# The routed slots of two mixture-of-experts stages walked by a hardware loop, with one slot more

## The diff under test

The number of slots goes from 39 to 40, so that slots and the 16 shared tiles together are a multiple of four. The walk over the routed slots has its first 8 steps as straight code, then a loop of 8 passes with 4 steps each (a register holds the pass), then 3 steps of straight code; it is the same on PE, ScalarE and VectorE. Inside the loop the values of the waits, the column of the gate scale and the place of the owners are computed from the register. The PE loads the owners at the start of every fourth step: those of the three slots behind, of this one and the next, five where it loaded four. GpSimd's and SyncE's programs stay straight code, with one slot more.

```diff
--- before.py
+++ after.py
@@ -41,7 +41,7 @@
 E, HID, TOPK = 8, 224, 2
 EE = E + 1
 HH = HID // 2
-SLOTS = TOPK * S // P + E - 1
+SLOTS = TOPK * S // P + E
 
 GT = 8
 TOP = 8
@@ -1884,7 +1884,6 @@
     DEEP = 4
     CHUNK = 4
     BEHIND = 7
-    AHEAD = 4
     COUNT_AFTER, INVERT_AFTER = 3, (11, 12)
     with Phase(nc, tag) as phase:
         sb, sem = phase.sb, phase.sem
@@ -1954,10 +1953,15 @@
         totals = bank[6][:, NT * E:2 * NT * E].rearrange("p (t e) -> p t e", e=E)
         slots = bank[7][:, 0:2 * SLOTS].rearrange("p (a j) -> p a j", a=2)
 
-        def routed_walk(step):
-
-            for like in range(NT, ALL + 3):
-                step(like // 4, like % 4, like)
+        def routed_walk(eng, step):
+
+            for n in range(8):
+                step(NT // 4 + n // 4, n % 4, NT + n)
+            with eng.Fori(NT // 4 + 2, ALL // 4) as i:
+                for n in range(4):
+                    step(i, n, NT + 8 + n)
+            for n in range(3):
+                step(ALL // 4, n, ALL + n)
 
         def there(like, lag, first=0, last=ALL):
             return first <= like - lag < last
@@ -1991,7 +1995,7 @@
                 sp.dma_start(rows.rearrange("(t p) d -> p t d", p=P), xn[:]).then_inc(rows_stored, 16)
 
                 for n in range(DEEP):
-                    sp.wait_ge(stored[n], len(range(n, SLOTS, DEEP)) * 16)
+                    sp.wait_ge(stored[n], SLOTS // DEEP * 16)
                 for n in range(NT // CHUNK):
                     for m in range(TOPK):
                         first = m * S + n * CHUNK * P
@@ -2010,16 +2014,16 @@
             def _(pe):
                 owners = {}
 
-                def know(first):
-
-                    if first == NT:
-                        pe.wait_ge(owners_known, 1)
-                    last = min(first + AHEAD, ALL)
-                    _, values = nc.values_load_multi_w_load_instructions(
-                        owner[0:1, first - NT:last - NT], engines=(mybir.EngineType.PE,), min_val=0, max_val=E - 1)
-                    for like in [like for like in owners if like < first - 3]:
-                        del owners[like]
-                    owners.update(zip(range(first, last), values))
+                def know(i, like):
+
+                    first, last = max(like - 3, NT), min(like + 2, ALL - 1)
+                    if first <= last:
+                        one = i * 4 + (first - like) - NT
+                        at = slice(one, one + last + 1 - first) if isinstance(one, int) else bass.ds(one, last + 1 - first)
+                        _, values = nc.values_load_multi_w_load_instructions(
+                            owner[0:1, at], engines=(mybir.EngineType.PE,), min_val=0, max_val=E - 1)
+                        owners.clear()
+                        owners.update(zip(range(first, last + 1), values))
 
                 def count():
                     pe.wait_ge(chosen_done, 1)
@@ -2083,12 +2087,15 @@
                         flip(i, n, tile)
                     if there(like, 1):
                         up(n + 1, tile - 1, like - 1)
-                    if like in range(NT, ALL, AHEAD):
-                        know(like)
                     if there(like, 2):
                         turn(n, tile - 2)
                     if there(like, 3):
                         down(n + 1, tile - 3, like - 3)
+
+                def routed_step(i, n, like):
+                    if n == 0:
+                        know(i, like)
+                    step(i, n, like)
 
                 pe.sem_inc(xs_done, 2)
                 pe.sem_inc(up_done, 2)
@@ -2101,7 +2108,8 @@
                     for m in range(TOPK):
                         if tile == INVERT_AFTER[m]:
                             invert(m)
-                routed_walk(step)
+                pe.wait_ge(owners_known, 1)
+                routed_walk(pe, routed_step)
 
             @block.scalar
             def _(act):
@@ -2119,8 +2127,10 @@
                         act.wait_ge(h_done, tile - 1 + 1)
                         if like - 1 < NT:
                             scale = 1.0
+                        elif isinstance(i, int):
+                            scale = found[:, 1, tile - 1 - NT:tile - NT]
                         else:
-                            scale = found[:, 1, tile - 1 - NT:tile - NT]
+                            scale = found[:, 1, bass.ds(tile - 1 - NT, 1)]
                         nc.scalar.activation(silu[(n + 1) % 2][:], up_bank[(n + 1) % 2][:, 0:HID],
                                              ACT.Silu, scale=scale).then_inc(silu_done, 1)
                     if there(like, 2):
@@ -2134,7 +2144,7 @@
                 for tile in range(NT):
                     step(tile // 4, tile % 4, tile)
                 act.wait_ge(slots_known, 2)
-                routed_walk(step)
+                routed_walk(act, step)
 
             @block.vector
             def _(dve):
@@ -2152,7 +2162,7 @@
                             nc.vector.tensor_tensor(h[(n + 1) % 2][:], up_bank[(n + 1) % 2][:, HID:2 * HID],
                                                     silu[(n + 1) % 2][:], ALU.mult).then_inc(h_done, 1)
                         else:
-                            at = slice(tile - 1 - NT, tile - NT)
+                            at = slice(tile - 1 - NT, tile - NT) if isinstance(i, int) else bass.ds(tile - 1 - NT, 1)
                             nc.vector.scalar_tensor_tensor(out=h[(n + 1) % 2][:], in0=up_bank[(n + 1) % 2][:, HID:2 * HID],
                                                            scalar=found[:, 1, at], in1=silu[(n + 1) % 2][:],
                                                            op0=ALU.mult, op1=ALU.mult).then_inc(h_done, 1)
@@ -2165,7 +2175,7 @@
                     if shared:
                         nc.vector.tensor_tensor(x[:, tile, :], x[:, tile, :], y, ALU.add).then_inc(y_taken, 1)
                     else:
-                        if i > NT // 4:
+                        if not isinstance(i, int) or i > NT // 4:
                             dve.wait_ge(stored[n], (i - NT // 4) * 16)
                         nc.vector.tensor_copy(rows_out[n][:], y).then_inc(y_taken, 1)
 
@@ -2304,7 +2314,7 @@
                 scalar(target[:], unfilled[:], -1.0, None, ALU.add).then_inc(slots_known, 1)
                 shared(14)
                 shared(15)
-                routed_walk(tile_step)
+                routed_walk(dve, tile_step)
                 for n in range(NT // CHUNK):
                     here = x[:, n * CHUNK:(n + 1) * CHUNK, :]
                     dve.wait_ge(loaded[n], TOPK * 16)
```

## The program it belongs to

```python
def reference(...):
...
    def _L0_ffn_ref(x, gate_w, w1, w2, w3, sw1, sw2, sw3, expert_bias):
...
        xf = x.reshape(T, dim)
        scores = jax.nn.softmax((xf @ gate_w).astype(jnp.float32), axis=-1)
        _, sel = jax.lax.top_k(scores + expert_bias[None, :], TOPK)
        top_scores = jnp.take_along_axis(scores, sel, axis=1)
        flat_sel = sel.reshape(-1)
        counts = jnp.bincount(flat_sel, length=E).astype(jnp.int32)
        order = jnp.argsort(flat_sel, stable=True)
        top_scores_sorted = top_scores.reshape(-1)[order]
        token_idx = order // TOPK
        routed_in = xf[token_idx] * top_scores_sorted[:, None]
        h = jax.nn.silu(jax.lax.ragged_dot(routed_in, w1, counts)) * jax.lax.ragged_dot(routed_in, w3, counts)
        routed_out = jax.lax.ragged_dot(h, w2, counts)
        out = jax.nn.silu(xf @ sw1) * (xf @ sw3) @ sw2
        out = out.at[token_idx].add(routed_out)
        return out.reshape(bs, slen, dim)
    x = L0_attn_a_hidden_states
    x = x + _L0_attn_a_ref(_layernorm(x, axis=-1), ...)
    x = x + _L0_ffn_ref(_layernorm(x, axis=-1), ...)
    x = x + _L0_attn_b_ref(_layernorm(x, axis=-1), ...)
    x = x + _L0_ffn_ref(_layernorm(x, axis=-1), ...)
    return x
```

## The kernel as it stood

| | us |
|---|---|
| median of the timed runs | 2739.52 (2726.18 to 2739.81) |
| the profiled execution's own time | 2739.52 |
| its span from first to last instruction | 2737.7 |
| PE matmuls busy | 2317.6 (85%) |
| VectorE busy | 1787.5 (65%) |
| ScalarE busy | 1675.1 (61%) |
| GpSimd busy | 705.5 (26%) |

### Profiler output for the unedited kernel

One profiled execution on the slowest core, in us unless ns is written; L12 is line 12 of the kernel. 1 busy time (PEld: TensorE's weight loads), 2 busy tenths in 40 slices (PEclk: granted clock), 3 DMA queues, 4 the chain that ended last, 5 costly groups with the idle time before them and its releaser, 6 DMA issues. The chain is left out here.

```text
span 2737.7 us, 41796 instructions
## 1 busy us (share of the span) xinstructions
PE 2317.6 (85%) x12536; PEld 1559.1 (57%) x12536; DVE 1787.5 (65%) x3722; ACT 1675.1 (61%) x3045; POOL 705.5 (26%) x970
## 2 busy tenths in 40 slices
PE   5856595558999899999999997995639999998995
PEld 2533363247878777777878885663314444434663
DVE  4798788875777677767767776524248778733523
ACT  2679587946777777777678765232307777763232
POOL 0205421533322422243225322163100000000163
PEclk9978797879999999999999998998759999976998
DMA  1011101141000000000001001323460303000124
GB/s 48 0 39 56 68 0 46 54 149 47 17 13 13 25 16 17 9 29 17 13 9 32 9 1 48 91 85 114 155 84 1 48 1 48 1 1 4 46 85 143
DMA packets 78069, 115.24 MB, mean 42 GB/s; under 512 B 24594, under 2 KB 52082, under 8 KB 74866
## 3 DMA queue, kind: packets, MB, share of 16 engines
q1 hardware_dynamic: 67796, 91.62, 12.3%
q0 software_dynamic: 10048, 20.86, 2.5%
HBM read 70.37 MB, written 41.68 MB: 41 GB/s over the span
## 5 line engine op out<-in xcount | busy, mean ns | idle before, releaser
L1394 DVE TENSOR_TENSOR aa_pt_lo<-psum,aa_pt_hi 128x512 fp32r<-128x512 f32 x544 | 350.2, 685 | 82.8 <-ACT aa_pt_hi L1324 80.0
L1845 DVE TENSOR_REDUCE ab_part_max<-psum 128x2 f32<-128x1024 f32 (+3 forms) x320 | 327.0, 1061 | 112.8 <-PE psum L1683 110.8
L1787 ACT ACTIVATE ab_prob<-psum 128x512 f32<-128x512 f32 (+3 forms) x640 | 297.4, 542 | 117.7 <-PE psum L1712 114.2
L1324 ACT ACTIVATE aa_pt_hi<-psum 128x512 fp32r<-128x512 f32 x544 | 297.2, 597 | 116.7 <-PE psum L1254 113.9
L1381 DVE CUSTOM_DVE_ANT_0 aa_prob<-psum,bias 128x512 f32<-128x512 f32 (+2 forms) x480 | 278.4, 597 | 114.7 <-PE psum L1244 96.1
L1208 POOL TENSOR_TENSOR x<-aa_y_out,x 128x256 f32<-128x256 f32 x256 | 188.2, 735 | 355.0 <-ACT aa_y_out L1342 310.2
L1242 PE MATMUL psum<-ka_hi,aa_q_hi 128*128 128x512 f32 (+3 forms) x640 | 267.9, 419 | 11.0 <-POOL aa_q_lo L1176 8.2
L1254 PE MATMUL psum<-ident,aa_prob 128*128 128x128 f32 x1600 | 252.9, 274 | 7.1 <-issue 5.7
L1316 ACT ACTIVATE aa_prob<-aa_prob,aa_neg_max 128x128 f32<-128x128 f32 (+11 forms) x192 | 228.0, 1188 | 43.9 <-DVE aa_neg_max L1387 42.3
L1712 PE MATMUL psum<-ab_q_stack,ab_k_stack 50*128 50x512 f32 (+3 forms) x640 | 240.0, 453 | 12.5 <-ACT ab_prob L1787 8.8
L1244 PE MATMUL psum<-ka_hi,aa_q_lo 128*128 128x512 f32 (+3 forms) x640 | 236.9, 370 | 2.1 <-issue 2.1
(11 more groups left out here) (337 smaller groups left out, 4727.5 us busy)
## 6 DMA issues: line engine op xcount, KB each, us to landing
q_rows<-ixt_q_out SPq DMA_DIRECT2D x64, 256.0 KB, 2.0
aa_q_row<-q_rows SPq DMA_DIRECT2D x64, 256.0 KB, 2.6
f_back<-done SPq DMA_DIRECT2D x16, 512.0 KB, 7.6
w<-in_w SPq DMA_DIRECT2D x6, 896.0 KB, 10.4
x<-in_hidden SPq DMA_DIRECT2D x2, 2048.0 KB, 11.2
ab_q_stack<-stash_q_hi SPq DMA_DIRECT2D x32, 128.0 KB, 10.8
ab_k_stack<-stash_k_hi SPq DMA_DIRECT2D x32, 128.0 KB, 11.9
ixt_wq_n<-in_Wq_nope_T SPq DMA_DIRECT2D x2, 1024.0 KB, 5.2
```

Source lines behind the costliest of these rows:

```text
L1324: nc.scalar.activation(pt_hi[(TB[t] + j) % RING][:], turn_bank[(TB[t] + j) % RING], ACT.Copy).then_inc(pt_hi_done, 1)
L1394: nc.vector.tensor_tensor(pt_lo[ring][:], turn_bank[(TB[t] + j) % RING], pt_hi[ring][:].bitcast(F32), ALU.subtract).then_inc(pt_lo_done, 1)
L1787: nc.scalar.activation(prob[i % 2][h][:, 0:w], t_bank[slot % RING][:, 0:w], ACT.Exp).then_inc(t_taken, 1)
L1845: nc.vector.tensor_reduce(part_max[e % 2][:, at:at + 5:4, part], s_pair[pair % 2][:, :, 0:w], AX.X, ALU.max).then_inc(s_used, 1)
```

## A guess before measuring

The PE was taken to set the pace in the walk over the routed slots. Slot 5.6 + load 9 + computed waits 3 + back edges 2 - stalls 4 = +15.6 us, about 2755 us, range 2737 to 2788.

## Timing with the edit

Slower: a run takes 1.2% more time than it did.

| | before | after |
|---|---|---|
| median of the timed runs, us | 2738.85 (2726.18 to 2739.81) | 2770.37 (2766.78 to 2771.85) |
| ratio | | 1.0124, 95% interval 1.0093 to 1.0155 |
| profiled execution's own time, us | 2739.52 | 2778.29 |

The changed kernel is 31.5 us slower. The page of the kernel after begins as follows; matmul time grew by 15 us, the span by 39.

What follows compares the result with a forecast made beforehand.

Steps and rivals of the forecast that it cites:

- The load's own term: Owners' load on PE's sequencer, about 1.1 us behind 0.87 us of down matmuls: 0.5 us exposed in 18 loads, 9 us.
- The loop: Walk over the routed slots: computed wait values cost 3 us, all 14 back edges 2 us.
- back edges of 3.1 us: Rival: each of fourteen back edges stops PE like the long attention loop's, adding 43 us, about 2796; three chances in twenty.
- The fortieth slot: One more slot in both expert stages, 2 x 2.81 = 5.6 us, all on the path.
- The stalls that straight code was to lose: In the walks, less straight code should take away the stalls behind PE's short waits: -4 us.

## Looking back

### Why the prediction was right on the time and wrong on its largest term

The forecast was 2755 us in a range of 2737 to 2788, slower the likeliest; measured were 2770.4, 31.5 us above the kernel before. The direction and the kind of cause were right, and the sum came to half of what was lost. That the time fell inside the range is partly luck: the load's work was taken far too short, while two other sizes were wrong in the opposite direction, the matmuls that hide the load (0.87 us against 2.4) and the loop's own cost (5 us against 1.1).

**The cause.** The kernel is slower because, at the head of each pass, the new load of the owners (the experts' numbers that the matmuls need) together with the loop's own small work keeps the PE's sequencer busy longer than the matmuls it has already queued. In the pass read out they last 2.4 us (the sequencer has sent the last of them by 1803.4, and it ends at 1805.8). The work there is 4.3 us: 0.5 for counter, branch and index, 1.8 from the start of the owners' load to the first value, 1.7 for its six values, 0.2 for two wait values. The rest, 1.9 us, is the PE's stop, in seven passes of each of the two walks, with two shorter ones of 0.8 to 1.3 us at the loads just before. All 18 stops sum to 30.9 us; a clock that fell three times adds some 5, and 9.5 us of waits for other engines and short waits for issue, which the straight kernel of 40 slots has, are gone. That makes 26.4 us, close to the 25.2 by which the walks are longer than in that kernel.

Neither part does it alone. Measured from first flip to last, the two walks together took 234.8 us as straight code of 40 slots with the old load. The new load in straight code made it 240.2 (+5.4), the loop with no load inside it, which then works with the wrong experts, 235.9 (+1.1), and both together 260.0 (+25.2). So taking the load out of the loop saved 24.1 us, and taking the loop away from the load 19.8; by the median times it was 18.1 and 10.8. With the same loop and a load of four values (0.34 us), even at the head of the pass, the stop was 0.26 us and the kernel took 2754.2 us.

**The load's own term: the step that failed.** The prediction took 0.33 us for the load, 0.15 us a value and five values, 1.1 us of work, against 0.87 us of matmuls that hide it, and put 0.5 us as exposed in each of 18 loads, 9 us in all. There were 18 stops, but they sum to 30.9 us, and by the walks the load in the loop costs 24.1. The work was too small in every part:
- The duration was read from loads of four values that began at a place divisible by four. The new ones have six and begin one place behind such a one: 1.47 us in straight code, 1.70 in the loop. With the place made divisible by four and nothing else changed the six took 0.82 us, the walks were 19.8 us shorter and the kernel took 2758.5 us. Loads of another shape stood in the trace before, since the last load of each walk has three values: one took 777 ns (the first row below, from 1875 to 1890 us), the other 923 (the second, from 2690 to 2712), the maximum in the row whose median is 333. It was in view and was not asked about.

```profile
L2018 PEldq TENSOR_LOAD <-f_owner x1: 777/777/777, 1876.9 to 1876.9; - x1
```

```profile
L2018 PEldq TENSOR_LOAD <-f_owner x1: 923/923/923, 2697.5 to 2697.5; - x1
```

- A pass loads six values, not five; the diff was miscounted.

The cover was too small as well, which worked the other way: the prediction counted the down matmuls alone, 0.87 us, where 2.4 us of matmuls were queued. Its own 1.1 us of work would have been hidden wholly behind them. The form of the term, work less cover, was right; both of its sizes were wrong.

The Trainium skill, "Runtime: NRT & Kernel Launch", section "Instruction fetch mechanics", puts register loads at about 200 ns a register even in bulk; the page has loads from HBM in view. In these loads from SBUF the six values from a place not divisible by four agree roughly, at 0.25 to 0.28 us each; six values from a divisible place, at 0.14, and four, 0.33 us together, don't, and the measurement decides.

**The loop: right, with one addition.** The prediction gave 2 us to fourteen back edges and 3 to computed waits, and three chances in twenty to back edges of 3.1 us, as the long attention loop shows at its end. Of the 5 us the loop without a load cost 1.1 over the same 40 slots in straight code, inside what the walks vary. The branch takes 0.25 us on the PE. So the short loop does not pay what the long one pays. The Trainium skill, "Runtime: NRT & Kernel Launch", section "Instruction fetch mechanics", says that a taken branch whose target isn't in the instruction window makes the sequencer fetch it first. That the short loop is nearly free and the long one isn't agrees with it, and no run here varied the body's length. The addition is that costs add up behind a spent queue: with the changed load in straight code the stops were 0.9 us. The loop's 0.5 us of head work, its 0.2 us for wait values and a load 0.2 us longer, the first two harmless alone, then counted in full and made them 1.9. Straight code with the changed load took 2759.6 us, the two together 2770.4.

**The clock: not foreseen.** The prediction has no term for it. Three of the sixteen passes took 15.0 to 15.1 us and not 13.4. The granted clock of the changed kernel, in three stretches of one of them and the next pass (from the stop on, then the rest of the pass, then the next; the clock follows the five busy times):

```profile
1848.00:1852.00 4.00, 4.00 (x10) 2.16 (x11) 0.00 (x0) 0.69 (x2) 0.98 (x1) 0.57 0.19 66
1852.00:1863.00 11.00, 9.11 (x40) 5.81 (x38) 3.38 (x8) 3.73 (x11) 6.86 (x7) 1.00 0.21 72
1863.00:1876.00 13.00, 11.50 (x48) 7.37 (x48) 3.39 (x8) 4.41 (x12) 7.51 (x8) 1.00 0.28 76
```

Right behind a stop of the PE the clock fell to near its lower level, 1.2 of 2.4 GHz, for about 4 us, at a price of 1.6 us. Three times that is 5 us. It happened behind 3 of the 14 stops of 1.9 to 2.1 us in the profiled execution. The kernel before kept 1.00 in both walks. So did the straight kernel with the changed load and the loop with six values from a divisible place, whose stops were 1.3 us at most. The trace does not say why these three stops and not the others.

**The fortieth slot: right.** Forecast 5.6 us, two steps of 2.81; the kernel before with 40 slots and nothing else had walks 7.0 us longer and took 2748.9 us, not clear of no change.

**The stalls that straight code was to lose: wrong.** The prediction took 4 us off. The short waits for ScalarE and VectorE did vanish from the changed kernel, but only because the PE now came late itself. With the loop kept and the load taken out such waits, now mostly for VectorE, were back: 12 us of PE waits in the two walks (1.7 of them at the load that stands ahead of the loop), against 9.5 in straight code of the same 40 slots and 8 before, waits for DMA left out. A loop does not remove them. In the two kernels with a loop and a load of four values single passes lost 3 to 6 us, in part to a granted clock that fell to 0.55 behind a PE wait of 2.8 us; what held up the other engines there stays open.

### What to carry to other kernels

Work that an engine's sequencer does by itself is free up to the time that the queued instructions last, and is paid in full beyond it: write down both sums at the place where the work stands, from the start times of the sequencer's rows. Take a load's duration only from rows of the same count and the same start. Load register values by fours from places divisible by four, and carry what is needed again over the back edge in registers. Where such a load stands, behind the up matmuls or at the head of the pass, made no difference that these runs show (2757.7 against 2754.2 us). A small cost measured alone says little where another cost has already used up the queue.

### What the runs showed of the hardware

- A load of register values from SBUF on the PE's sequencer took 0.33 us for four values at a place divisible by four, 0.82 for six at such a place, and 1.47 for six one place behind it. Three values took 0.76 to 0.97 us, at places 0, 3, 36, 37 and 40: more than four values from a place divisible by four.
- The load of six in the loop took 1.48 us in the first pass and 1.62 to 1.72 behind a back edge, by the same instruction; the reason is not shown.
- Each loaded value kept the sequencer 0.3 us, of which 0.15 is the register operation shown.
- The branch back of a short loop took 0.25 us at most on the PE, 0.05 on ScalarE and VectorE.
- Behind a stop of 1.9 to 2.1 us the granted clock fell in 3 of 14 cases, from 1.00 to about half for some 4 us; in two kernels with stops of 1.3 us at most it did not fall in the walks.
